# Four more products on zeros in TensorE's waits ahead of the first attention's softmax

## What was changed

`keep_clock(b, wait)` issues `IDLE[wait]` products of a 128x128 and a 128x512 view of the bf16 zeros into the whole of PSUM bank b. The change calls it at three more places: one product between the bias product of k and the wait for XT, two between the q product and the wait for ctxp, and one between the wait for `pick` and the wait for mxT. What they write is overwritten by the next product in that bank that starts a sum.

```diff
-IDLE = dict(x1=6, x4=5, x4T=1)
+IDLE = dict(x1=6, x1T=1, km=2, mxT=1, x4=5, x4T=1)
...
             pe.wait_ge(ld["first"], 16)
             pe.matmul(ps[:, B_K, 2 * TOK:3 * TOK], ident[:], f("bk").to_broadcast([128, TOK]), start=True, stop=False)
+            keep_clock(B_ST[1], "x1T")
             pe.wait_ge(M["x1T_sb"], 1)
             pe.matmul(ps[:, B_K, 2 * TOK:3 * TOK], f("wk"), XT[:], start=False, stop=True).then_inc(F["k"], 1)
             pe.matmul(ps[:, B_Q, 2 * TOK:3 * TOK], f("wq"), XT[:], start=True, stop=True).then_inc(F["q"], 1)
+            keep_clock(B_ST[1], "km")
             pe.wait_ge(ld["ctx"], 16)
...
             pe.wait_ge(M["pick_set"], 1)
+            keep_clock(B_LORA[2], "mxT")
             pe.wait_ge(M["mxT_sb"], 1)
```

## The program it belongs to

```python
n = layernorm(x)                                 # x: 16 x 64 x 128
k = split_heads(n @ Wk + bk)                     # 16 heads of 8
q = split_heads(n @ Wq + bq)
v = split_heads(ctx @ Wv + bv)
attn = softmax(q @ k.T + shifted_causal_mask)    # row 0 sees itself, row i sees columns < i
x = x + tanh(g_xattn[0]) * (gelu((attn @ v) @ W1 + b1) @ W2 + b2)
...                                              # then three more layers; the change leaves their code as it is
```

## The kernel as it stood

| what | us |
|---|---|
| median of 3 runs, slowest core | 55.78 (55.71 to 55.83) |
| the profiled execution's own time | 55.63 |
| span of its cores 0 to 7, first to last instruction | 53.6, 53.7, 53.8, 53.9, 53.3, 53.2, 53.5, 53.7 |
| TensorE busy, in a span of 53.9 | 47.5 (88%) |
| VectorE, ScalarE, GpSimd busy | 26.7, 20.4, 19.7 |
| share of the chain that ended last: TensorE, the load of ctxp | 65%, 9% |

### Profiler output for the unedited kernel

How to read it: one execution, slowest core, us unless ns; L and a number is a source line. 1 busy time by engine, 2 the same in 40 slices (tenths; PEclk the granted TensorE clock), 3 DMA queues, 4 the chain that set the end, 5 groups by cost and what they waited for, 6 DMA issues and landing times.

```text
span 53.9 us, 1235 instructions; the slowest of 8 cores (53.2 to 53.9 us)
## 1 busy us (share of the span) xinstructions
PE 47.5 (88%) x432; PEld 38.3 (71%) x432; DVE 26.7 (49%) x95; ACT 20.4 (38%) x58; POOL 19.7 (37%) x71
## 2 busy tenths in 40 slices
PE   2996499998999989999989899789999999999920
PEld 0354358787897968979365755189999999999910
DVE  2032537378837359710244391625836648437720
ACT  4511300179571453285230993016521430431300
POOL 4795703999100965486104001240594000000000
PEclk9999999999999999999999999999999999999999
DMA  0394998999989999999400000000000000000001
GB/s 0 81 138 142 248 301 285 295 288 303 331 273 329 305 313 309 232 280 271 135 5 0 0 0 0 0 0 0 0 0 0 0 18 0 0 0 0 0 0 49
DMA packets 5638, 6.65 MB, mean 123 GB/s; under 512 B 672, under 2 KB 3872, under 8 KB 5632
## 3 DMA queue, kind: packets, MB, share of 16 engines
q1 hardware_dynamic: 5632, 6.57, 43.6%
HBM read 6.50 MB, written 0.07 MB: 122 GB/s over the span
## 4 chain that ended last, share of the span: by engine, by line
PE 65%; DMA 9%; DVE 7%; ACT 5%; POOL 3%; issue 3%; SPq 1%; DVEq 0%; ACTq 0%
PE ps L704 16%; PE ps L719 10%; DMA ctxp<-in_ctx 9%; PE ps L400 4%; POOL rstd L285 3%; PE ps L630 3%; PE ps L678 3%; PE ps L606 2%; PE ps L499 2%; DVE mx L890 2%; PE ps L528 2%; PE ps L665 2%; PE ps L532 2%; PE ps L557 2%; PE ps L414 2%
## 5 line engine op out<-in xcount | busy, mean ns | idle before, releaser
L704 PE MATMUL ps<-XT,ew 128*128 128x128 f32 x76 | 9.7, 276 | 0.0
L704 PEld LDWEIGHTS ps<-XT,ew 128*128 128x128 f32 x76 | 9.0, 192 | 0.0
L719 PE MATMUL ps<-ew,am 128*128 128x128 f32 (+1 forms) x48 | 6.7, 278 | 0.0
L285 POOL TENSOR_TENSOR rstd<-sumsq,neghalf 128x1 f32<-128x1 f32 x5 | 2.8, 552 | 9.1 <-ACT square L755 8.7
L719 PEld LDWEIGHTS ps<-ew,am 128*128 128x128 f32 (+1 forms) x48 | 6.0, 191 | 0.1
L410 PE MATMUL ps<-zeros 128*128 128x512 bf16 x12 | 4.4, 506 | 1.0 <-DVE zeros L865 1.0
L1013 DVE TENSOR_TENSOR am<-ps,sg 128x384 f32<-128x384 f32 x4 | 2.2, 557 | 3.1 <-PE ps L704 2.9
L285 POOL TENSOR_TENSOR rstd<-mv,neghalf 128x1 f32<-128x1 f32 x5 | 2.7, 555 | 1.3 <-DVE mv L847 1.1
L410 PEld LDWEIGHTS ps<-zeros 128*128 128x128 bf16 x12 | 1.3, 123 | 2.6 <-issue 1.3
L863 DVE TENSOR_TENSOR YN<-ps,rstd 128x128 f32<-128x128 f32 x3 | 0.9, 291 | 4.5 <-POOL rstd L285 4.5
L1004 DVE SCALAR_TENSOR_TENSOR X<-ps,wexp,X 128x128 f32<-128x128 f32 x8 | 2.8, 345 | 0.7 <-PE ps L719 0.3
(11 more groups left out here) (222 smaller groups left out, 107.1 us busy)
## 6 DMA issues: line engine op xcount, KB each, us to landing
ew<-in_w SPq DMA_DIRECT2D x4, 384.0 KB, 7.6
ew<-in_w SPq DMA_DIRECT2D x4, 320.0 KB, 7.1
ew<-in_w SPq DMA_DIRECT2D x8, 128.0 KB, 5.6
mlp<-in_mlp SPq DMA_DIRECT2D x1, 521.0 KB, 7.2
qw<-in_qw SPq DMA_DIRECT2D x1, 384.0 KB, 5.5
ew<-in_w SPq DMA_DIRECT2D x8, 48.0 KB, 6.7
late<-in_late SPq DMA_DIRECT2D x1, 271.0 KB, 7.5
ctxp<-in_ctx SPq DMA_DIRECT2D x1, 256.0 KB, 5.1
```

The costliest lines, as they stand in the source:

```text
L285: return g.tensor_tensor(power(name)[0], src, exponent[:], ALU.pow)
L704: last = pe.matmul(dst, ew1[:, e // 2, at:at + 128], XT[:], start=True, stop=True)
L719: last = pe.matmul(ps[:, B_OE + e % 2, 0:D], am[0:kn_, e % 2, j, :], ew2[0:kn_, e, j, :], start=(i == 0), stop=(i == NCHUNK - 1))
```

## Expected

TensorE's serial chain in the front was taken to bound the kernel; core costs of about 0.05, 0.4 and 0.65 us were taken to lengthen the slowest core by about 0.45, giving 56.2 us, between 55.85 and 56.55.

## On the chip

New time over old: 1.0167, so slower.

| | before, us | changed, us |
|---|---|---|
| median of four runs each | 55.75 (55.53 to 55.83) | 56.47 (56.36 to 56.85) |
| ratio | | 1.0167 (95% interval 1.0136 to 1.0199) |
| profiled execution | 55.63 | 56.42 |
| its spans, cores 0 to 7 | as above | 54.0, 53.6, 54.1, 53.8, 54.7, 53.6, 54.3, 53.8 |

A forecast was written before the change was run, and what follows sets the result against it.

The forecast's parts named there:

- the product ahead of mxT: Between the last k1v1 pair and the products on mxT: its 0.22 us fits the wait all but 0.05 us.
- serial time in TensorE's chain: In the front, TensorE runs one chain in program order; anything added delays the rest unless it fits into a wait.
- the product ahead of XT: Between k's bias product and k product: fits its wait at full clock, adds 0.2 to 0.3 us on 1.2 GHz cores.
- The pair between q and v: Two products after q: free on core 3, whose ctxp was late; 0.35 to 0.43 us on core 4 and similar cores.
- The sum over eight cores: Whole kernel: about 0.05 us on core 3, 0.4 at full clock, 0.65 on cores 2 and 7; slowest core about 0.45.
- The way to the other side: Denser front brings 2.4 GHz earlier on cores like 2 and 7, late ctxp hides the pair: about 55.55 us; faster 0.10.

## Looking back

### Why the prediction had the direction and sized the loss too small

The main cause of the slower time: at two of the three new places TensorE on most cores was not waiting, or waited for less time than the new product takes, and products on zeros that stream 512 columns went into its chain there. With the pair after q alone the mean span of a core grew by 0.38 us, with the product ahead of mxT alone by 0.14, with both by 0.52; with all four in place but 64 columns wide it grew by 0.00. In return nothing was won: in the profiled execution before the change every core was at 2.4 GHz from about 6.6 us on, and from the products on mxT to the end the two kernels' cores need 43.4 to 43.6 us alike.

The forecast was 56.2 us, 0.42 more than the 55.78 it started from, a ratio of 1.0075. Measured were 56.47 us and 1.0167. The mechanism, serial time in TensorE's chain, was right. The step that failed is the price of the product ahead of mxT, 0.05 us in the forecast and 0.14 to 0.17 measured; the price of the product ahead of XT was wrong the other way. These terms explain about 0.1 of the 0.30 us that were missing. The rest stands in how far the slowest core lay above the mean core in the first four runs, and its cause stays open.

- **The pair between q and v** was forecast at 0.35 to 0.43 us on cores whose ctxp had landed, as its 0.44 us less a gap of 0.09, of which under 0.1 might hide in a later wait, and at nothing on the one core seen to wait for ctxp. The size is right, the way to it not quite: the gap took nothing in, q to v went from 0.31 to 0.75 us, 0.09 came back in the scores' wait for Km and 0.05 was lost again, 0.40 in all from q to the transpose of the maxima (3.16 to 3.56 us). Alone the pair gave +0.38 in mean span. A core whose ctxp came at 7.03 us still sat idle for 0.46 us behind the pair. The forecast took the six cores it didn't show for ones without such a wait; on core 6 of the kernel before ctxp was late too, with 0.51 us from q to v.
- **The product ahead of mxT** was forecast at 0.05 us, since 0.17 us lay open between the end of the last ctxp pair's issue (10.27) and the next start (10.44) and a product streams for 0.22. This is the mis-sized term: it cost 0.14 us at that place and 0.03 more up to the products of the attention weights with v, and alone 0.14 in mean span. Of the open 0.17 us only about 0.08 could be filled, because some 0.09 us passes between a product on the full 128x128 array and the first of the 32-row ones: in the runs with the product, the next start came 0.31 us behind its own, not 0.22. At 64 columns it did fit.
- **The product ahead of XT** was forecast free at 2.4 GHz and at 0.2 to 0.3 us on cores still at 1.2 GHz, which made them the slowest cores of the sum. This is the second mis-sized term. The forecast counted only how late k starts, and k does start later on such cores, by 0.28 to 0.32 us (0.85 and 0.89 instead of 0.57 behind the bias product). But q follows k more closely: 0.43 us behind it instead of 0.59 on a core that was at 1.2 GHz throughout, and 0.22 on one where 2.4 GHz came before k. From the transpose of x to q that leaves 1.50 and 1.32 us, where such a core before the change needed 1.37; the slowest core of the profiled execution after it needed 1.52. Alone the product changed the mean span by 0.00 us (-0.09 to 0.10) and the slowest core's by 0.02.
- **The sum over eight cores** was 0.05 us on the late-ctxp core, 0.4 on five ordinary ones and 0.65 on two slow-clock ones, which is 0.42 in the mean of the eight. (By the same figures the slowest core would have gone from 53.9 to 54.45 us, 0.55 more and not the 0.45 that the forecast took.) With the terms as measured, ordinary cores grow by 0.57 us (0.40 + 0.17), and the mean span over all cores grew by 0.51 us in the repeat and by 0.54 in the first four runs, against the kernel before in the runs of single parts. That the forecast came so near this mean is partly luck, as its two wrong terms had opposite signs.
- **What is left of the first measurement**: its four runs had the slowest core 0.70 us above the mean core (54.80 to 54.10), where the other kernels on a chip at full clock had 0.38 to 0.44. In the repeat on another chip the slowest core grew by 0.45 us (0.27 to 0.60) and the ratio was 1.0112 (1.0063 to 1.0162). So about 0.5% of the first ratio isn't accounted for. In its profiled execution one core had x late and the clock late at once; but such a core also stood in the run with the pair alone (transpose at 5.13 us, at 1.2 GHz up to q, span 54.5 us). Whether the first four runs met more of them by chance, or whether it belongs to that chip, stays open. The cost of the parts, 0.84% by the sum of the three single runs' ratios (0.78 + 0.22 - 0.16), agrees with the repeat.
- **The way to the other side**, an earlier 2.4 GHz through the denser front, did not show: no gain in the run with the product ahead of XT alone (ratio 0.9956 to 1.0013), the one new product that stands before that clock has come on some cores. In the profiled executions the cores that were late with it reached it between about 5.4 and 6.8 us, with this product and without it.

### What to carry to other kernels

A wait instruction in the code isn't a wait in time: read on every core, not only on the slowest, whether the engine really stood idle there, and for how long (between q and v the engine stood idle for 0.86 us on one core, and on most cores only for 0.09, none of which a product on zeros could use). A filler must be narrower than the gap less what passes between products of different shapes; at 512 columns these cost 0.52 us in mean span, at 64 columns nothing. Where the clock is already up and doesn't fall without them, fillers have nothing to keep.

### What the runs showed of the hardware that was not expected

About 0.09 us passes from the end of a 128x128 product's stream to the first 32-row or 64-column product, beside 0.22 us from start to start within the same shape; a filler ahead of such a change of shape can't use it (q to v was 0.31 us without products on zeros between them; with the two of them, which stream for 0.22 each, v still starts 0.53 behind the first). A wait instruction that is already met doesn't make it: between the product ahead of XT and k stands one too, and there the starts are 0.22 us apart (core 1 of the changed kernel, 5.14 to 5.36). What does make it was not tried.

The chip on which the whole change was repeated granted 0.81 of the clock in the experts (45 to 54 us of core 5). Its mean clocks were 0.96 to 0.98 on most cores, on the kernel before as well, and it needed 0.8 to 1.0 us more for both kernels. The Trainium skill, "TensorE: Matmul & The Clock Gate", section "Seeing it yourself", tells of a peak-current limit that takes a whole die to 13/16 of the clock. The granted 0.81 to 0.82 of cores 4 to 7 in that stretch agrees with that figure; "a whole die" is not what cores 0 to 3 showed in the same stretch (0.90, 0.90, 1.00, 1.00), and the chip of the single-part runs stayed at 1.00 up to 50 us on every core of its profiled executions. A difference between kernels must therefore come from runs on the same chip.
